# Transposes of the identity added ahead of turnings in a three-layer scan kernel on one core

## The chip, the core and the metric

The kernel runs on one core of a Trainium2 chip. The core has five engines that run side by side and wait for each other on semaphores: TensorE (PE; its weight loads are listed apart as PEld), VectorE (DVE), ScalarE (ACT), GpSimd (POOL) and SyncE (SP, which starts DMA transfers). The metric is the device time of one execution in microseconds; several executions are timed and their median is compared.

TensorE's clock has two levels here. The profile prints the granted clock as a share of full speed: 1.00 is 2.4 GHz, 0.50 is 1.2 GHz.

## The reference

Tokens are 2 batches of 1024, each with 128 features. Four residual blocks follow one another: a Mamba block, a product with the signs of a 128x128 matrix, a gated linear recurrence, and the product with the signs again. Each starts with a layer norm. The Mamba block takes most of the work:

```python
def _L0_attn_a_ref(x, ...):
    xr = x @ in_proj_w + in_proj_b
    x_in, res = (xr[..., :D_INNER], xr[..., D_INNER:])          # D_INNER = 256
    xc = silu(conv_b + sum(xp[:, k:k + l, :] * conv_w[k] for k in range(4)))
    d_raw, Bm, Cm = jnp.split(xc @ x_proj_w + x_proj_b, 3, axis=-1)   # 16 states each
    delta = softplus(d_raw @ dt_proj_w + dt_proj_b)
    dA = exp(delta[..., None] * A)
    dBx = (delta * xc)[..., None] * Bm[:, :, None, :]
    # per token: h = dA_t * h + dBx_t ; y = sum over the 16 states of h * c_t
    y = ys + xc * D_skip
    return y * silu(res) @ out_proj_w + out_proj_b

x = x + _L0_attn_a_ref(_layernorm(x), ...)
x = x + ffn(_layernorm(x))          # ffn: einsum('bsi,oi->bso', x, sign(weight))
x = x + _L0_attn_b_ref(_layernorm(x), ...)
x = x + ffn(_layernorm(x))
```

## The kernel before

The 2048 tokens are cut into 4 chunks of 512 (`NCH`), and the scan takes one of the 16 states of one chunk at a time: 64 steps, numbered `s`. A step is a pipeline through four engines.

- ScalarE makes `bxT`, the input product delta * xc * B with tokens on the partitions (four instructions, line 786), and `dA`, the decay (two halves, line 796). In step 8 of each chunk GpSimd makes `bxT` instead, and in step 0 the product `bxd` needs no turning.
- TensorE turns `bxT` into a PSUM bank `bx` (helper `turn`, line 1101): eight 128x128 transposes, four for each half of the 256 channels. The 60 turned products are counted by `t`; half h of product t goes to bank `(2 * t + h) % 3`, which must first have been read by the scan of the half that held it. The helper `claim` puts that wait down.
- VectorE runs the recurrence over the 512 tokens of each half (line 1071) from `dA` and `bx` into `hst`.
- GpSimd multiplies `hst` with the replicated C row into `hC` (line 586), and TensorE turns `hC` back and adds it up in `yT` (line 1281). GpSimd may run four steps ahead of those turnings (`hC` has four buffers).

Stage 1 (norm, input products `xc`, `res`, the projection `proj` into `pj`, delta, `u`) of the chunks to come and stage 2 (all that follows the scan) of the chunk that is done are laid between the steps. Two tables, `S1` and `S2`, give each task its half step, and every engine runs its tasks in that one order; nothing overtakes on an engine. `bTp` is the turning of `pj` (line 1175), after which ScalarE copies the B columns out as `bT` (line 686); `uTp0` is the first half of the turning of `u` (line 1193). The stage tasks use the PSUM banks `side0` to `side2` in rotation, so that a task may find its bank still unread. In the parts `S1_PARTS`, number 2 is chunk 1 and number 3 is chunk 2.

`keep_warm` is there already: the entries of `WARM` use it in the first chunk and in the tail. It transposes the identity into the first 128 columns of a bank, n times. What it writes is overwritten by the task that owns the bank.

Of the kernel before, what the change touches and what calls it, by code (L numbers as in the profile page):

```python
# [18 lines left out]
N_BXT, N_BX, N_BXD, N_DA, N_H, N_HC, N_BREP, N_XC = 4, 3, 1, 6, 4, 4, 1, 3  # L19
# [33 lines left out]
def by_pool(s):  # L53

    return s % NS in BY_POOL
# [12 lines left out]
def turned_before(s):  # L68

    return s - direct_before(s)  # L70
# [95 lines left out]

WARM = dict(xlnp=24, xc=4, proj=(0, 6), dt=(10, 6), op=0, xsp=34, wo=8)


# [3 lines left out]
def build(nc, x, in_w, in_b, conv_w, conv_b, xp_w, xp_b, dt_w, dt_b, a_log, d_skip, op_w, op_b,  # L175
# [6 lines left out]
    with ctx:  # L182
# [84 lines left out]
        bx = [ps(f"bx{i}") for i in range(N_BX)]  # L267
# [3 lines left out]
        def bank_plan():  # L271
# [48 lines left out]
        bxT_done, bxT_pool, bx_ready, bxd_done, dA_done, scan_done, hc_done, hcv_done, red_done = (  # L320
            sem(n) for n in "bxT_done bxT_pool bx_ready bxd_done dA_done scan_done hc_done hcv_done red_done".split())
# [764 lines left out]
        def _(pe):  # L1086
            read_out = {}

            def claim(bank, reader):

                if bank.name in read_out:
                    pe.wait_ge(*read_out[bank.name])
                read_out[bank.name] = reader
                return bank
# [9 lines left out]
            def keep_warm(bank, n):  # L1104


                for i in range(n):
                    nc.tensor.transpose(bank[:, 0:128], ident[:, :], ident[:, :])  # L1108
# [17 lines left out]
            def stage1(p, now):  # L1126
                c, j0, j1 = S1_PARTS[p]
                t0, t1, n = 128 * j0, 128 * j1, 128 * (j1 - j0)
                if "xlnp" in now:
                    bank = claim(plan["1", p, "xlnp"], (s_xlnT, p + 1))  # L1130
                    if p == 0:
                        keep_warm(bank, WARM["xlnp"])
                        vbank = claim(bx[0], (s_vec, 1))
                        pe.wait_ge(ld_vec, N_LD_VEC)
                        nc.tensor.transpose(vbank[:, 0:R_END], vrows[:, :], ident[0:R_END, 0:R_END]).then_inc(s_vps, 1)
                    normalised(pe, p)
                    turn(bank, xln[:, j0:j1, :], s_xlnp)
                    if p == 0:
                        keep_warm(bx[1], WARM["xc"])
                for h in range(H):  # L1140
                    if f"xc{h}" in now:
                        bank = claim(plan["1", p, f"xc{h}"], (s_xh[h], p + 1))
                        pe.wait_ge(s_xlnT, p + 1)
                        pe.wait_ge(s_wtap, h + 1)
                        for t in range(KC):
                            last = nc.tensor.matmul(bank[:, 0:n], wtap[:, t, h * 128:(h + 1) * 128],  # L1146
                                                    xlnT[:, t0 + t:t1 + t], start=(t == 0), stop=(t == KC - 1))
                            if t == 0 and t0 == 0 and c % HPB == 0:

                                pe.wait_ge(s_corr, 1)  # L1150
                                pe.wait_ge(s_early, 2)
                                nc.tensor.matmul(bank[:, 0:KC - 1], cw3[:, h * 128:(h + 1) * 128], early[:, :],
                                                 start=False, stop=False)
                        last.then_inc(s_xcp[h], 1)
                    if f"res{h}" in now:
                        bank = claim(plan["1", p, f"res{h}"], (s_rh[h], p + 1))
                        pe.wait_ge(s_xlnT, p + 1)
                        pe.wait_ge(ld_win, 16)
                        nc.tensor.matmul(bank[:, 0:n], win[:, DI + h * 128:DI + (h + 1) * 128],
                                         xlnT[:, KC - 1 + t0:KC - 1 + t1], start=True, stop=True).then_inc(s_resp[h], 1)  # L1160
                if "proj" in now:
                    bank = claim(plan["1", p, "proj"], (s_pj, p + 1))
                    if c == 0:
                        keep_warm(bank, WARM["proj"][p])
                    pe.wait_ge(s_xc, p + 1)
                    pe.wait_ge(ld_xp, N_LD_XP)
                    for h in range(H):
                        last = nc.tensor.matmul(bank[0:3 * NS, 0:n], xpw[:, h, :], xc[:, c % N_XC, h, t0:t1], start=(h == 0),
                                                stop=(h == H - 1))
                    last.then_inc(s_projp, 1)  # L1170
                if "bTp" in now:
                    bank = claim(plan["1", p, "bTp"], (s_bT, p + 1))
                    pe.wait_ge(s_pj, p + 1)
                    for j in range(j0, j1):
                        last = nc.tensor.transpose(bank[:, (j - j0) * 3 * NS:(j - j0 + 1) * 3 * NS], pj[:, j * 128:(j + 1) * 128],
                                                   ident[0:3 * NS, 0:3 * NS])
                    last.then_inc(s_bTp, 1)
                for h in range(H):
                    if f"dt{h}" in now:
                        bank = claim(plan["1", p, f"dt{h}"], (s_abs[h] if c else s_relu[h], p + 1))  # L1180
                        if c == 0 and h == 0:
                            keep_warm(bank, WARM["dt"][p])
                        pe.wait_ge(s_pj, p + 1)
                        nc.tensor.matmul(bank[:, 0:n], dtw[:, h * 128:(h + 1) * 128], pj[0:NS, t0:t1], start=True,
                                         stop=True).then_inc(s_dtp[h], 1)
                for q in range(j0 // 2, j1 // 2):
                    if f"uTp{q}" in now:
                        bank = claim(plan["1", p, f"uTp{q}"], (s_uT, 2 * c + q + 1))
                        pe.wait_ge(s_u, p + 1)
                        for j in range(2):  # L1190
                            for h in range(H):
                                t = (2 * q + j) * 128
                                last = nc.tensor.transpose(bank[:, j * DI + h * 128:j * DI + (h + 1) * 128],
                                                           u[:, h, t:t + 128], ident[:, :])
                        last.then_inc(s_uTp, 1)
                if p == 0 and "uTp0" in now:
                    bank = claim(bx[2], (s_fft, 1))
                    pe.wait_ge(s_fctr, 1)
                    nc.tensor.transpose(bank[:, 0:D], ffw[:, :], ident[:, :]).then_inc(s_fps, 1)

            def stage2(p, now):
# [12 lines left out]
                if "op" in now:  # L1214
                    bank = claim(plan["2", p, "op"], (s_x1, p + 1))
                    if c == NCH - 1 and j0 == 0:
                        keep_warm(bank, WARM["op"])
                    pe.wait_ge(s_yg, H * (p + 1))
# [40 lines left out]
            def step(s, half):  # L1259
                if half == 0 and 0 <= s < STEPS and not direct(s):  # L1260
                    t = turned_before(s)
                    if by_pool(s):
                        pe.wait_ge(bxT_pool, by_pool_before(s) + 1)
                    else:
                        pe.wait_ge(bxT_done, t - by_pool_before(s) + 1)
                    for h in range(H):
                        bank = claim(bx[(2 * t + h) % N_BX], (scan_done, 2 * s + h + 1))
                        turn(bank, bxT[:, t % N_BXT, :, h * 128:(h + 1) * 128], bx_ready)
                r = s - LAG
                if half == 1 and 0 <= r < STEPS:  # L1270


                    c, n = r // NS, r % NS
                    multiplied(pe, r)
                    for q in range(2):
                        if n == 0:
                            claim(yT[q], (s_yev, 2 * c + q + 1))
                        for j in range(2):
                            for h in range(H):
                                t = (2 * q + j) * 128  # L1280
                                last = nc.tensor.matmul(yT[q][:, j * DI + h * 128:j * DI + (h + 1) * 128],  # L1281
                                                        hC[:, r % N_HC, h, t:t + 128], ident[:, :], is_transpose=True,
                                                        start=(n == 0 and j == 0 and h == 0),
                                                        stop=(n == NS - 1 and j == 1 and h == H - 1))
                    last.then_inc(red_done, 1)
# [26 lines left out]
```

## Time and profile before

| | |
|---|---|
| median of 3 runs | 325.87 us (325.55 to 328.27) |
| profiled execution, its own time | 329.51 us |
| its span, first to last instruction | 327.8 us |
| mean granted TensorE clock in it | 0.938 |
| busy: PE, PEld, DVE, ACT, POOL | 271.0, 208.0, 273.0, 269.7, 253.7 us |

The profiled execution took 3.64 us more than the median of the timed ones, and 1.7 us of its time lie outside the span. Its stretches are numbered by the time from the span's start. TensorE's busy time includes the time that matmuls are in its pipeline, so it does not say how near the engine is to its peak.

### The profile page before, as it was taken

The page shows a single profiled execution, that of the slowest core. Times are in us where ns is not written, and L with a number is a line of the kernel's source. Part 1 is how long each engine was busy: PE and PEld are TensorE (multiplying, and loading weights), DVE is VectorE, ACT ScalarE, POOL GpSimd, SP SyncE. Part 2 cuts the span into 40 slices and gives each one's busy share as a digit, 9 for nine tenths or more (in the row PEclk, how much of TensorE's full clock was granted, in tenths as well). Part 3 has the DMA queues.
Part 4 walks back from the last instruction along what each step waited for, and adds up shares of the span by engine and source line. Part 5 has one row for each costly group of instructions (what it writes and reads, how often), then busy time and mean ns, then how long its engine had stood idle before and what let it go on. Part 6 is the DMA issues. An engine that isn't in the chain of part 4 may idle for free. (4 is left out here: it accounts for less than half of the span.)

```text
span 327.8 us, 5277 instructions
## 1 busy us (share of the span) xinstructions
PE 271.0 (83%) x1650; PEld 208.0 (63%) x1650; DVE 273.0 (83%) x433; ACT 269.7 (82%) x545; POOL 253.7 (77%) x231
## 2 busy tenths in 40 slices
PE   5998597674999788689899998678876896997984
PEld 5764343574967666566567795545565885766873
DVE  2738839599896999489999999867899999997796
ACT  1179989999999898999999989988999896643250
POOL 2433369899999798899869989999998997942532
PEclk9899879798799999589999998998997999999999
DMA  7405200304303302303003304003123024000002
GB/s 217 131 4 184 112 0 0 131 0 155 112 32 130 126 3 58 113 0 115 15 9 121 128 5 145 23 0 130 31 98 126 5 58 136 2 0 0 3 2 64
DMA packets 9487, 22.32 MB, mean 68 GB/s; under 512 B 1322, under 2 KB 6420, under 8 KB 7412
## 3 DMA queue, kind: packets, MB, share of 16 engines
q1 hardware_dynamic: 9172, 21.20, 19.2%
q10 hardware_dynamic: 288, 0.79, 0.8%
q8 instruction: 13, 0.21, 0.3%
q14 instruction: 14, 0.11, 0.1%
HBM read 20.68 MB, written 1.31 MB: 67 GB/s over the span
## 5 line engine op out<-in xcount | busy, mean ns | idle before, releaser
L586 POOL TENSOR_TENSOR hC<-hst,crep 128x512 f32<-128x512 f32 x124 | 176.4, 1452 | 20.4 <-DVE hst L1071 13.2
L786 ACT ACTIVATE bxT<-uT,bT 128x256 f32<-128x256 f32 x224 | 95.0, 498 | 0.0
L1101 PE MATMUL bx<-ident,bxT 128*128 128x128 f32 x480 | 69.7, 289 | 24.7 <-ACT bxT L786 17.7
L796 ACT ACTIVATE dA<-delta,aneg 128x512 f32<-128x512 f32 x128 | 84.7, 713 | 0.0
L1101 PEld LDWEIGHTS bx<-ident,bxT 128*128 128x128 f32 x480 | 57.2, 148 | 41.8 <-ACT bxT L786 27.1
L1071 DVE TENSOR_TENSOR_SCAN hst<-dA,hst,bx 128x512 f32<-128x512 f32 x60 | 73.0, 1263 | 11.4 <-ACT dA L796 5.5
L1071 DVE TENSOR_TENSOR_SCAN hst<-dA,bx 128x512 f32<-128x512 f32 x60 | 69.3, 1201 | 14.2 <-PE bx L1101 10.1
L1281 PE MATMUL yT<-ident,hC 128*128 128x128 f32 x512 | 70.7, 285 | 1.2 <-ACT ysb L737 1.1
L1281 PEld LDWEIGHTS yT<-ident,hC 128*128 128x128 f32 x512 | 62.4, 148 | 6.5 <-issue 4.0
L1207 PE MATMUL side<-xT,wkg 128*128 128x512 f32 (+1 forms) x64 | 29.8, 578 | 3.6 <-ACT xT L719 1.8
L1146 PE MATMUL side<-xlnT,wtap 128*128 128x512 f32 (+1 forms) x64 | 26.9, 562 | 0.0
L475 POOL TENSOR_SCALAR ve<-mv 128x4 f32<-128x4 f32 (+1 forms) x19 | 4.3, 225 | 28.5 <-DVE mv L860 27.8
L478 POOL TENSOR_TENSOR rstd<-ve,powers 128x4 f32<-128x4 f32 (+2 forms) x19 | 20.3, 1066 | 1.6
L857 DVE BATCH_NORM_STATS2 st<-xt 128x6 f32<-128x128 f32 x64 | 14.2, 281 | 5.4 <-DMA xt<-in_L_attn_a_x_dram 4.9
L1146 PEld LDWEIGHTS side<-xlnT,wtap 128*128 128x128 f32 x64 | 12.7, 208 | 8.9 <-issue 8.1
L1207 PEld LDWEIGHTS side<-xT,wkg 128*128 128x128 f32 x64 | 11.1, 198 | 10.5 <-issue 7.3
L514 POOL TENSOR_TENSOR delta<-scc,delta 128x1024 f32<-128x1024 f32 (+1 forms) x4 | 8.8, 2197 | 10.3 <-DVE delta L909 10.3
L719 ACT ACTIVATE xT<-side 128x512 f32<-128x512 f32 (+1 forms) x10 | 5.5, 547 | 13.4 <-PE side L1101 13.4
L600 ACT ACT_TABLE_LOAD x9 | 11.5, 1283 | 2.0 <-PEq L1302 1.7
L1108 PE MATMUL side<-ident 128*128 128x128 f32 x78 | 10.9, 301 | 1.6 <-POOL ident L461 1.6
L1108 PEld LDWEIGHTS side<-ident 128*128 128x128 f32 x78 | 10.0, 157 | 2.2 <-POOL ident L461 1.6
L1114 PE MATMUL side<-opw,yg 128*128 128x128 f32 x56 | 8.2, 305 | 3.4 <-issue 3.4
(184 smaller groups left out, 410.1 us busy)
## 6 DMA issues: line engine op xcount, KB each, us to landing
crep<-bc_scr SPq DMA_DIRECT2D x16, 1024.0 KB, 4.9
xt<-in_L_attn_a_x_dram SPq DMA_DIRECT2D x4, 256.0 KB, 3.8
brep<-bc_scr SPq DMA_DIRECT2D x4, 256.0 KB, 3.2
out_dram<-xt SPq DMA_DIRECT2D x3, 256.0 KB, 2.3
crep<-in_L_attn_a_conv_w_dram ACTq DMA_DIRECT2D x1, 512.0 KB
wkg<-in_L_attn_b_W_ugg_dram SPq DMA_DIRECT2D x1, 384.0 KB, 4.2
win<-_L_attn_a_in_proj_w_dram ACTq DMA_DIRECT2D x1, 256.0 KB, 3.4
out_dram<-xt SPq DMA_DIRECT2D x2, 128.0 KB, 1.8
```

What stands on the lines that cost most here:

```text
L478: nc.gpsimd.tensor_tensor(rstd[i][:, 0:n, j0:j1], ve[i][:, 0:n, j0:j1], powers[:, 0:n, j0:j1], ALU.pow).then_inc(s_rstd[norm_place(i)], 1)
L586: nc.gpsimd.tensor_tensor(hC[:, s % N_HC, h], states(s)[:, h], crep[:, q % N_CREP, s % PER_CREP, :], ALU.mult).then_inc(hc_done, 1)
L600: act.preload_act_table_set(name)
L786: last = nc.scalar.activation(bxT[:, t % N_BXT, j, :], uT[:, par, j, :], ACT.Copy, scale=bT[:, par, j, n:n + 1])
L796: nc.scalar.activation(dA[:, s % N_DA, h, :], delta[:, par, h, :], ACT.Exp, scale=aneg[:, h, n:n + 1]).then_inc(dA_done, 1)
L857: nc.vector.bn_stats(st[i][:, j, :], src[:, j, :]).then_inc(s_bst[norm_place(i)], 1)
L1071: nc.vector.tensor_tensor_scan(out=states(s)[:, h, :], data0=dA[:, s % N_DA, h, :], data1=src, initial=0.0 if first else kept(s, h), op0=A ...
L1101: last = nc.tensor.transpose(bank[:, j * 128:(j + 1) * 128], src[:, j, :], ident[:, :])
L1108: nc.tensor.transpose(bank[:, 0:128], ident[:, :], ident[:, :])
L1146: last = nc.tensor.matmul(bank[:, 0:n], wtap[:, t, h * 128:(h + 1) * 128], xlnT[:, t0 + t:t1 + t], start=(t == 0), stop=(t == KC - 1))
L1207: nc.tensor.matmul(bank[:, 0:t1 - t0], wkg[:, lo:lo + 128], xT[:, t0:t1], start=True, stop=True).then_inc(ready[h], 1)
L1281: last = nc.tensor.matmul(yT[q][:, j * DI + h * 128:j * DI + (h + 1) * 128], hC[:, r % N_HC, h, t:t + 128], ident[:, :], is_transpose=True ...
```

## The change

Numbers of identity transposes are given for 14 of the 60 turned products, for the turning of `pj` of chunk 2 and for the turning of `u` of chunk 1: 96, 16 and 10, together 122. At the 14 places TensorE claims the bank of the product's first half, transposes the identity into it, and only then waits for `bxT`. At the other two the transposes stand between the claim of the bank and the wait for `pj` or `u`. Only TensorE's queue changes; the other engines have the same instructions in the same order.

```diff
+WARM_STEPS = {5: 14, 6: 5, 9: 5, 10: 10, 19: 5, 20: 5, 29: 4, 39: 5, 41: 14, 42: 5, 43: 5, 44: 6, 48: 5, 55: 8}
+WARM_BT, WARM_UT = {3: 16}, {2: 10}
 WARM = dict(xlnp=24, xc=4, proj=(0, 6), dt=(10, 6), op=0, xsp=34, wo=8)
...
                 if "bTp" in now:
                     bank = claim(plan["1", p, "bTp"], (s_bT, p + 1))
+                    keep_warm(bank, WARM_BT.get(p, 0))
                     pe.wait_ge(s_pj, p + 1)
...
                         bank = claim(plan["1", p, f"uTp{q}"], (s_uT, 2 * c + q + 1))
+                        if q == 0:
+                            keep_warm(bank, WARM_UT.get(p, 0))
                         pe.wait_ge(s_u, p + 1)
...
                     t = turned_before(s)
+                    if t in WARM_STEPS:
+                        keep_warm(claim(bx[2 * t % N_BX], (scan_done, 2 * s + 1)), WARM_STEPS[t])
                     if by_pool(s):
                         pe.wait_ge(bxT_pool, by_pool_before(s) + 1)
                     else:
                         pe.wait_ge(bxT_done, t - by_pool_before(s) + 1)
                     for h in range(H):
-                        bank = claim(bx[(2 * t + h) % N_BX], (scan_done, 2 * s + h + 1))
+                        bank = bx[(2 * t + h) % N_BX]
+                        if h or t not in WARM_STEPS:
+                            claim(bank, (scan_done, 2 * s + h + 1))
                         turn(bank, bxT[:, t % N_BXT, :, h * 128:(h + 1) * 128], bx_ready)
```

In the rows of order, `x3` is a count and the names behind "waits" are semaphores: `scan_done` counts VectorE's scans, `bxT_done` ScalarE's input products, `s_xlnT` ScalarE's copies of the turned norm output, `s_pj` its copies of the projection, `s_abs1` its reading of the second delta product, `s_u` VectorE's `u`, and `hc_done` GpSimd's products. TensorE's queue before, from product 10 to the turning of `u` of chunk 1:

```order
L1101 MATMUL bx2<-ident,bxT 128x128 [waits scan_done,bxT_done]
L1101 MATMUL bx2<-ident,bxT 128x128 x3
L1101 MATMUL bx0<-ident,bxT 128x128 [waits scan_done]
L1101 MATMUL bx0<-ident,bxT 128x128 x3
L1193 MATMUL side2<-ident,u 128x128 [waits s_u,s_abs1]
L1193 MATMUL side2<-ident,u 128x128 x3
```

The same piece of TensorE's queue now (its lines count two more from the top of the file, and up to nine more further down):

```order
L1110 MATMUL bx2<-ident 128x128 [waits scan_done]
L1110 MATMUL bx2<-ident 128x128 x9
L1103 MATMUL bx2<-ident,bxT 128x128 [waits bxT_done]
L1103 MATMUL bx2<-ident,bxT 128x128 x3
L1103 MATMUL bx0<-ident,bxT 128x128 [waits scan_done]
L1103 MATMUL bx0<-ident,bxT 128x128 x3
L1110 MATMUL side2<-ident 128x128 [waits s_abs1]
L1110 MATMUL side2<-ident 128x128 x9
L1198 MATMUL side2<-ident,u 128x128 [waits s_u]
L1198 MATMUL side2<-ident,u 128x128 x3
```

Ten transposes now stand ahead of the wait for `bxT_done`, and ten ahead of the wait for `s_u`; the waits for the banks have moved onto the first of each.

TensorE's queue before, from product 23 to the turning of `pj` of chunk 2 (bank `side2`) and the next turning of `hC`:

```order
L1101 MATMUL bx1<-ident,bxT 128x128 [waits scan_done,bxT_done]
L1101 MATMUL bx1<-ident,bxT 128x128 x3
L1101 MATMUL bx2<-ident,bxT 128x128 [waits scan_done]
L1101 MATMUL bx2<-ident,bxT 128x128 x3
L1175 MATMUL side2<-ident,pj 128x48 [waits s_pj,s_xlnT]
L1175 MATMUL side2<-ident,pj 128x48 x3
L1281 MATMUL yT0<-ident,hC 128x128 [waits hc_done]
```

The same piece now:

```order
L1103 MATMUL bx1<-ident,bxT 128x128 [waits scan_done,bxT_done]
L1103 MATMUL bx1<-ident,bxT 128x128 x3
L1103 MATMUL bx2<-ident,bxT 128x128 [waits scan_done]
L1103 MATMUL bx2<-ident,bxT 128x128 x3
L1110 MATMUL side2<-ident 128x128 [waits s_xlnT]
L1110 MATMUL side2<-ident 128x128 x15
L1178 MATMUL side2<-ident,pj 128x48 [waits s_pj]
L1178 MATMUL side2<-ident,pj 128x48 x3
L1290 MATMUL yT0<-ident,hC 128x128 [waits hc_done]
```

Sixteen transposes now stand between the wait for `s_xlnT`, which frees the bank, and the turning of `pj`.

## Rows read from the trace of the kernel before

**Rows 1.** Stretches: length, busy us (count) by engine, granted clock, DMA share, GB/s.
```profile
47.00:260.00 213.00, 175.87 (x1105) 135.90 (x1105) 186.38 (x224) 204.61 (x403) 195.14 (x148) 0.93 0.20 70
```
**Rows 2.** The same view: stretches at half clock, and one at full clock.
```profile
38.72:45.55 6.83, 6.08 (x14) 3.49 (x15) 2.86 (x3) 6.83 (x15) 6.83 (x6) 0.50 0.00 0
...
79.68:86.51 6.83, 5.60 (x27) 5.63 (x28) 6.26 (x6) 6.83 (x16) 6.83 (x5) 0.50 0.12 42
86.51:107.42 20.91, 20.91 (x133) 15.65 (x131) 16.63 (x14) 19.26 (x40) 20.71 (x16) 1.00 0.29 101
130.88:141.12 10.24, 7.42 (x36) 6.57 (x35) 5.12 (x5) 10.12 (x20) 9.03 (x14) 0.50 0.30 101
...
219.63:223.04 3.41, 3.41 (x4) 1.38 (x5) 3.38 (x4) 1.82 (x2) 3.41 (x2) 0.50 0.36 113
```
**Rows 3.** TensorE's timeline: start, length, operation, [idle before, who ended it]; identity transposes.
```profile
8.79 1.06 PE L1108 MATMUL bx<-ident 128*128 128x128 f32 x4
...
20.19 1.31 PE L1108 MATMUL yT<-ident 128*128 128x128 f32 x10
```
**Rows 4.** Who waited for whom over the span: us in total, times, longest.
```profile
PE bx L1101 <- ACT bxT L786: 17.7, 14, 2.9
PE bx L1101 <- DVE hst L1071: 6.9, 10, 1.5
```
**Rows 5.** TensorE's timeline, 78 to 107 us.
```profile
78.00 1.09 PE L1101 MATMUL bx<-ident,bxT 128*128 128x128 f32 x8 [1.81 <-ACT bxT L786]
80.91 1.08 PE L1193 MATMUL side<-ident,u 128*128 128x128 f32 x4 [1.82 <-DVE u L932]
81.79 1.91 PE L1281 MATMUL yT<-ident,hC 128*128 128x128 f32 x8
...
90.65 1.04 PE L1101 MATMUL bx<-ident,bxT 128*128 128x128 f32 x8
...
106.38 1.04 PE L1281 MATMUL yT<-ident,hC 128*128 128x128 f32 x8
```
**Rows 6.** ScalarE's timeline, the same stretch.
```profile
87.55 1.69 ACT L786 ACTIVATE bxT<-uT,bT 128x256 f32<-128x256 f32 x4
...
107.46 1.09 ACT L737 ACTIVATE ysb<-yT 128x512 f32<-128x512 f32 x2 [1.59 <-PE yT L1281]
```
**Rows 7.** VectorE's and GpSimd's timelines behind it.
```profile
106.24 2.45 DVE L1071 TENSOR_TENSOR_SCAN hst<-dA,hst,bx 128x512 f32<-128x512 f32 x2 [2.64 <-PE bx L1101]
...
113.23 2.52 POOL L586 TENSOR_TENSOR hC<-hst,crep 128x512 f32<-128x512 f32 x2 [2.23 <-DVE hst L1071]
```
**Rows 8.** TensorE's timeline at the turning of `pj` of chunk 2.
```profile
135.19 0.66 PE L1175 MATMUL side<-ident,pj 48*128 48x48 f32 x4 [2.82 <-ACT xlnT L635]
135.78 1.97 PE L1281 MATMUL yT<-ident,hC 128*128 128x128 f32 x8
```
**Rows 9.** ScalarE's timeline there.
```profile
134.54 0.60 ACT L635 ACTIVATE xlnT<-side 128x512 f32<-128x512 f32 x1
...
138.16 0.21 ACT L686 ACTIVATE bT<-side 128x64 f32<-128x64 f32 x1
```
**Rows 10.** GpSimd's timeline there.
```profile
137.92 1.28 POOL L586 TENSOR_TENSOR hC<-hst,crep 128x512 f32<-128x512 f32 x1 [0.49 <-PE yT L1281]
...
141.62 2.37 POOL L520 TENSOR_TENSOR delta<-delta,sca 128x1024 f32<-128x1024 f32 x1
```
**Rows 11.** VectorE's timeline there.
```profile
143.18 1.28 DVE L1071 TENSOR_TENSOR_SCAN hst<-dA,hst,bx 128x512 f32<-128x512 f32 x1 [0.71 <-PE bx L1101]
144.37 1.92 DVE L926 TENSOR_TENSOR delta<-delta,scd 128x1024 f32<-128x1024 f32 x1
```
**Rows 12.** TensorE's timeline at product 39.
```profile
202.12 0.68 PE L1101 MATMUL bx<-ident,bxT 128*128 128x128 f32 x4 [0.99 <-DVE hst L1071]
```
**Rows 13.** ScalarE's timeline, 221 to 224 us.
```profile
221.72 0.60 ACT L729 ACTIVATE tgi<-side 128x512 f32<-128x512 f32 x1 [0.86 <-PE side L1207]
223.32 0.60 ACT L729 ACTIVATE kb<-side 128x512 f32<-128x512 f32 x1 [1.00 <-PE side L1207]
```

## Prediction

> **What bounds the kernel now.** I read the busy times by stretch first. From 47 to 260 us ScalarE is busy 204.61 of 213.00 us, GpSimd 195.14 and VectorE 186.38 [rows 1]. No engine alone sets the time: ScalarE has 8.4 us of idle time there, and anything that saves TensorE's time shows in the end only where TensorE was what ScalarE, GpSimd or VectorE waited for. The second thing to see is the clock, 0.93 of full speed on average in this stretch [rows 1]. It comes as full speed with stretches at half speed between [rows 2]. The third is TensorE's own waits: 17.7 us in 14 waits for ScalarE's `bxT`, and 6.9 us in 10 waits for VectorE's scans [rows 4]. The first kind is a wait for data, the second a wait for a bank; that difference decides below, because the change fills a bank only after it has claimed it.
>
> So the questions are which half-clock stretches have cost anything, which of them the new transposes take away, and where these transposes do not lie in a wait.
>
> **What one transpose costs.** Ten transposes of the identity at full clock took 1.31 us, four at half clock 1.06 us [rows 3]. The last of a row takes about 0.27 us at full clock and 0.42 at half (an estimate from the same two rows, with equal spacing). That leaves (1.31 - 0.27) / 9 = 0.115 us each at full clock, and (1.06 - 0.42) / 3 = 0.213 us at half. All 122 together are 14.0 us of TensorE's time at full clock.
>
> **The 12 places that wait for data** (products 5, 6, 9, 10, 19, 20, 29, 41 to 44, and `u` of chunk 1). The numbers fit into the waits: at product 10 ten transposes (1.15 us) against a wait of 1.81 us, at `u` another ten against 1.82 us [rows 5]. I cost them at nothing, and the wait hides them; if it were gone, product 10 would come up to 1.15 us later.
>
> What they give is clock. After the two waits of 1.81 and 1.82 us the clock is at half from 79.68 to 86.51 us [rows 2, 5]. TensorE is busy for 5.60 us of that stretch, and from 86.51 to 107.42 it does not stop for a moment (20.91 of 20.91 us) [rows 2]: it has fallen behind and works off a queue, up to the turnings of `hC` at 106.38 [rows 5] that ScalarE had waited 1.59 us for [rows 6]. VectorE had waited 2.64 us for a turned product there, GpSimd 2.23 us behind VectorE [rows 7]. With twenty more transposes in 76 to 80 us the clock should stay up.
>
> How much earlier would that queue be done? Half of the 5.60 us, 2.8 us, is the top. But TensorE would soon have caught up with ScalarE: the product that it turns at 90.65 [rows 5] is ready at 87.55 + 1.69 = 89.24 us [rows 6]. So it can gain 90.65 - 89.24 = 1.4 us at most from there on, less about 0.1 for the wait itself. I take **1.3 us**, which the 1.59, 2.64 and 2.23 us of the other three can all follow. The ends are 0 (the clock falls somewhere else instead) and 1.4.
>
> A rule of the Trainium skill speaks against this. First the row: from 80.91 to 86.51 us TensorE does nothing but turnings, and behind them the clock is at 1.00 [rows 2, 5]. The Trainium skill (TensorE: Matmul & The Clock Gate, Part 4: PE-mode transpose) says that transposes do not count as activity in the way matmuls do and that the full clock does not engage for them. By it this gain would be 0; the trace disagrees.
>
> **The turning of `pj` of chunk 2.** This wait of 2.82 us is not for `pj`. The wait is for ScalarE's `xlnT` copy [rows 8], which ends at 134.54 + 0.60 = 135.14 us [rows 9] and frees bank `side2`. The order of the new kernel has the same semaphore on the first of the sixteen transposes. They start where the wait ends, and push back all that stands behind them on TensorE: the turning of `pj`, then the turnings of `hC`. The clock is at half there, 130.88 to 141.12 [rows 2]. Step by step, in the times of the old trace:
> - The sixteen take 16 x 0.213 = 3.4 us at half clock, 135.19 to 138.6.
> - `pj` then takes about 0.5 us, and eight turnings of `hC`, the clock being up again by then, 1.04 us as at 106.38 [rows 5] in place of 1.97 [rows 8]. They end at about 140.1 us. Before they ended at 135.78 + 1.97 = 137.75.
> - GpSimd waited for just these, 0.49 us until 137.92 [rows 10]. It now goes on 2.3 us later, and so does its delta, which ended at 141.62 + 2.37 = 143.99.
> - VectorE's next delta needs that. VectorE was free for it only at 143.18 + 1.28 = 144.46 [rows 11], so 0.4 us are absorbed and it loses **1.9 us**. ScalarE's `bT`, at 138.16 [rows 9], waits for `pj` until 139.1, about 1 us, inside that loss.
>
> The ends: if the sixteen ran at full clock (1.8 us), with 0.4 for `pj`, the turnings would end at 138.4, GpSimd would lose 0.7 and VectorE 0.3. If the clock stays at half for all of it, they end at 141.1, and VectorE loses 2.9 us. I take 1.9 because the wait ahead is as long as before and nothing new is done in it, so that the transposes start at half clock as the turning of `pj` did.
>
> **The other places that wait for a bank** (products 39, 48 and 55). At 39 the wait was 0.99 us for a scan [rows 12], so five transposes come behind it, 0.6 to 1.1 us. The turned halves lie in their banks some time before VectorE reaches them, and I cost these three at nothing; without that cover 39 alone would cost up to 1.1 us.
>
> **The sum.** 329.51 - 1.3 + 1.9 = 330.1 us against the profiled execution. That one is 3.64 us above the median of the timed runs, and these spread over 2.7 us by themselves. Which waits bring the clock down in a given run, one trace does not show. I apply the difference to the median: 325.87 + 0.6 = **326.5 us**, no change. For this kernel 1% (3.3 us) is about what a measurement can tell from no change.
>
> **Rivals.**
> - *The sixteen alone count (slower).* In the runs that make the median the stretch at 80 us may not be at half clock, or its gain is lost again before 130 us. Then 1.9 to 2.9 us stand alone: 327.8 to 328.8. It decides from the point at which TensorE's gain ahead of 130 us is under 1 us. For it: the wait at 135.19 is certain, since it is a bank's; the gain is not. Against it: 1.59 us of ScalarE's idle time that can go. A further us, from product 39 or from GpSimd and VectorE in each other's way, would bring it beyond 329.1.
> - *The clock gains more than I count (faster).* ScalarE also waited 0.86 and 1.00 us for products at half clock at 221 and 223 us [rows 13]. No transposes were added in the 4 us before, but a shift of the work could move this fall as well. With 1.3 + 1.86 us gained and 0.3 lost the time is 325.87 - 2.9 = 323.0. Against it: the half-clock stretch from 38.72 [rows 2] lies ahead of every added transpose and stays.
> - *The change does not do what it says.* Transposes of the identity leave the clock alone. Then no gain, the sixteen and all behind them at half clock: 325.87 + 2.9 = 328.8. Against it: the rise at 86.51. (The Trainium skill's rule in Part 4: PE-mode transpose of TensorE: Matmul & The Clock Gate would make this the case.)
>
> **How the numbers follow.** Forecast, the two nearly cancel (-1.0 to +1.6 us about no change): 0.52. The sixteen alone: 0.25, of which about 0.12 beyond 1%. More clock gain: 0.18, of which 0.10 beyond 1%, since it takes all gains at once and some luck. No effect on the clock: 0.05, half of it beyond 1%. So faster 0.10, slower 0.16 with a little for what I have not seen, same 0.74. The range reaches from the faster rival, 323.0, to the end of the slower one, 328.8, and 0.3 us further on both sides, which the lowest timed run lies from the median: 322.7 to 329.1.
>
> **What would show it.** In the profile of the changed kernel: full clock from 76 to 90 us, and ScalarE's wait of 1.59 us for `ysb` down to about 0.3; sixteen identity transposes that begin where the `xlnT` copy ends, take over 3 us, and a GpSimd wait for `yT` behind them of over 2 us in place of 0.49; the fall of the clock at 38.7 us still there. I am wrong if the sixteen lie inside the wait after all, if the clock still falls near 80 us, or if ScalarE's wait at 107 us stays although it does not.

## The result, and the profile after

The changed kernel is **slower**. Timed in turns on the same chip it took 330.76 us in the median of 13 runs (328.44 to 336.54), the kernel before 328.27 us in the median of 13 (325.29 to 331.01). The ratio is 1.0095, with a 95% interval from 1.0064 to 1.0126: 3.1 us lost, where no change was forecast. The 325.87 us that the forecast starts from is the median of three of those runs; ten more put the kernel before 2.4 us higher. The ratios here and below leave out runs that lie over 1.5% above the fastest of their kernel (2 of 13 of either kernel here, but 5 and 6 of 12 for the versions `only80` and `again80`), and the medians hold all runs.

The profiled execution took 333.43 us, with a span of 331.7 us, against 329.51 and 327.8 before; these two executions lie 2.7 and 1.2 us above the medians. Near 80 us the clock did what was forecast, and the time went the other way. The view of stretches (length, busy us with counts of PE, PEld, DVE, ACT and POOL, then the granted clock, DMA share, GB/s) has for 47 to 260 us, and for the stretch that was at half clock before:

```profile
47.00:260.00 213.00, 180.21 (x1178) 139.87 (x1179) 187.20 (x212) 200.55 (x396) 189.24 (x143) 0.95 0.19 70
...
79.68:86.51 6.83, 6.04 (x52) 5.33 (x50) 6.83 (x7) 6.83 (x16) 6.83 (x6) 1.00 0.15 56
```

The clock of the 213 us rises from 0.93 to 0.95, that of 79.68 to 86.51 us from 0.50 to 1.00; but ScalarE is busy for 4 us less and GpSimd for 6 us less than in [rows 1]. Something makes them wait. To find where, I took from both traces the end of VectorE's scan in each step and subtracted, after minus before. Scan s is that of step s; negative is earlier than before:

```
step        5      9     15     16     18     21     23     25     27     46     47     63
us      -2.40  -2.37  -3.56  +1.39  +0.07  +1.62  +1.64  +2.12  +5.02  +5.06  +3.38  +3.91
```

There are two jumps upward: 5.2 us from step 15 to step 21, and 3.4 us from step 23 to step 27.

**The first jump, near 91 us.** Ahead of it all goes as forecast. TensorE's timeline (start, length, engine, line, operation, count, [idle before, who ended it]) has the fills of product 10 and of the turning of `u`, and waits of 0.72 and 0.65 us where 1.81 and 1.82 stood [rows 5] (the view begins at 74 us and leaves out the first transpose of product 10):

```profile
73.78 1.15 PE L1110 MATMUL bx<-ident 128*128 128x128 f32 x9
75.65 1.09 PE L1103 MATMUL bx<-ident,bxT 128*128 128x128 f32 x8 [0.72 <-ACT bxT L788]
76.58 1.25 PE L1110 MATMUL side<-ident 128*128 128x128 f32 x10
78.48 0.66 PE L1198 MATMUL side<-ident,u 128*128 128x128 f32 x4 [0.65 <-DVE u L934]
```

Then VectorE reaches step 16, the first of chunk 1, whose input `bxd` needs no turning. VectorE's and GpSimd's timelines of the changed kernel there:

```profile
90.71 8.28 DVE L1073 TENSOR_TENSOR_SCAN hst<-dA,hst,bxd 128x512 f32<-128x512 f32 x2
...
89.31 7.42 POOL L588 TENSOR_TENSOR hC<-hst,crep 128x512 f32<-128x512 f32 x6
97.89 2.17 POOL L588 TENSOR_TENSOR hC<-hst,crep 128x512 f32<-128x512 f32 x1 [1.16 <-DVE hst L1073]
```

and the same two groups of the kernel before:

```profile
94.15 3.45 DVE L1071 TENSOR_TENSOR_SCAN hst<-dA,hst,bxd 128x512 f32<-128x512 f32 x2
...
91.88 9.26 POOL L586 TENSOR_TENSOR hC<-hst,crep 128x512 f32<-128x512 f32 x6
```

The two scans take 8.28 us in place of 3.45. Taken singly, it is the first half: 7.10 us, from 90.71 to 97.81, against 1.31 before. No wait is shown, the instruction itself is long. All that it had to wait for was there before it began: the last input, `dA`, ended at 90.51 us, `bxd` at 89.34, and GpSimd's product of step 12, which frees its `hst` buffer, at 87.00. GpSimd ran six products (steps 13 to 15) back to back from 89.31 us on, 1.24 us each, until it had none left and waited for this very scan (1.16 us). In the kernel before GpSimd paid instead, a little: six products in 9.26 us, two of them 2.19 us long. What the scan held back is late in turn: TensorE for the scan's bank, VectorE for TensorE, GpSimd (a wait of 3.72 us for `yT`), and ScalarE's `ysb`, whose wait was to go from 1.59 us [rows 6] to 0.3 and became 5.51:

```profile
100.22 0.65 PE L1103 MATMUL bx<-ident,bxT 128*128 128x128 f32 x4 [3.10 <-DVE hst L1073]
...
107.86 2.45 DVE L1073 TENSOR_TENSOR_SCAN hst<-dA,hst,bx 128x512 f32<-128x512 f32 x2 [4.19 <-PE bx L1103]
...
109.07 1.08 ACT L739 ACTIVATE ysb<-yT 128x512 f32<-128x512 f32 x2 [5.51 <-PE yT L1290]
```

Part of this jump is clock again. Behind TensorE's wait of 3.10 us the granted clock is 0.50 from 101.09 to 104.51 us, a fall that the kernel before does not have. From step 18 to step 21, behind that stretch, 1.55 us of the 5.2 are lost. `nobt` and `only80` below also have a fall there and lose the same 1.5 us; in `btinside` the scan is held for 6.10 us, TensorE waits only 2.16, the clock stays up, and the whole jump is 2.5 us.

**The second jump, near 140 us,** is at the sixteen. They begin where the `xlnT` copy has ended (136.55 + 0.60 us), at half clock, as forecast. TensorE, then GpSimd and VectorE behind it, which answer to [rows 8, 10 and 11]:

```profile
137.20 3.67 PE L1110 MATMUL side<-ident 128*128 128x128 f32 x16 [2.61 <-ACT xlnT L637]
140.81 0.66 PE L1178 MATMUL side<-ident,pj 48*128 48x48 f32 x4
141.40 1.39 PE L1290 MATMUL yT<-ident,hC 128*128 128x128 f32 x8
...
142.96 1.28 POOL L588 TENSOR_TENSOR hC<-hst,crep 128x512 f32<-128x512 f32 x1 [3.50 <-PE yT L1290]
...
146.65 2.36 POOL L522 TENSOR_TENSOR delta<-delta,sca 128x1024 f32<-128x1024 f32 x1
...
149.04 2.28 DVE L928 TENSOR_TENSOR delta<-delta,scd 128x1024 f32<-128x1024 f32 x1 [1.35 <-POOL delta L522]
```

GpSimd waits 3.50 us for `yT` in place of 0.49, VectorE 1.35 us for GpSimd's delta, and ScalarE's `bT` waits 1.22 us. Not all of the jump is the sixteen's: VectorE is 0.5 us later at step 25 (2.12 against 1.64 us), whose scans end at 136.32 us, before the first of the sixteen starts.

### The profile page after: what moved, and what is told of

Same layout as the page of the kernel before. It is cut to its first block and busy times, and to the rows that moved or that the text cites. A ratio compares the mean times of both kernels' runs of the same rounds, so it can differ in the third digit from the quotient of the medians.

```text
span 331.7 us, 5505 instructions
## 1 busy us (share of the span) xinstructions
PE 278.0 (84%) x1772; PEld 215.0 (65%) x1772; DVE 279.2 (84%) x433; ACT 270.3 (81%) x545; POOL 252.3 (76%) x231
## 3 DMA queue, kind: packets, MB, share of 16 engines
HBM read 20.68 MB, written 1.31 MB: 66 GB/s over the span
## 5 line engine op out<-in xcount | busy, mean ns | idle before, releaser
L1103 PE MATMUL bx<-ident,bxT 128*128 128x128 f32 x480 | 67.8, 282 | 17.8 <-ACT bxT L788 10.1
L1103 PEld LDWEIGHTS bx<-ident,bxT 128*128 128x128 f32 x480 | 54.7, 143 | 33.5 <-ACT bxT L788 15.1
L1290 PE MATMUL yT<-ident,hC 128*128 128x128 f32 x512 | 67.6, 277 | 1.2 <-ACT ysb L739 1.1
L1290 PEld LDWEIGHTS yT<-ident,hC 128*128 128x128 f32 x512 | 59.4, 143 | 6.5 <-issue 4.3
L1212 PE MATMUL side<-xT,wkg 128*128 128x512 f32 (+1 forms) x64 | 28.2, 550 | 5.2 <-ACT xT L721 2.0
L1148 PE MATMUL side<-xlnT,wtap 128*128 128x512 f32 (+1 forms) x64 | 25.7, 540 | 0.0
L1110 PE MATMUL side<-ident 128*128 128x128 f32 x104 | 16.3, 322 | 4.2 <-ACT xlnT L637 2.6
L1110 PEld LDWEIGHTS side<-ident 128*128 128x128 f32 x104 | 14.8, 169 | 5.2 <-ACT xlnT L637 3.0
L1110 PE MATMUL bx<-ident 128*128 128x128 f32 x100 | 13.8, 278 | 2.1 <-DVE hst L1073 2.1
L1110 PEld LDWEIGHTS bx<-ident 128*128 128x128 f32 x100 | 11.7, 144 | 4.5 <-DVE hst L1073 4.0
```

Of the source, the lines that this page charges most:

```text
L1103: last = nc.tensor.transpose(bank[:, j * 128:(j + 1) * 128], src[:, j, :], ident[:, :])
L1212: nc.tensor.matmul(bank[:, 0:t1 - t0], wkg[:, lo:lo + 128], xT[:, t0:t1], start=True, stop=True).then_inc(ready[h], 1)
```

## The experiments

Three theories were put against each other. *The sixteen alone:* they are the whole loss, and the other fills give about 1 us. *The held scan:* the sixteen cost, and besides, the fills near 80 us change the times so that VectorE's scan of step 16 is held behind GpSimd's products. *Every fill costs:* the transposes at all 14 places take time. Each version below was timed 12 times and profiled once.

**1. Without the sixteen, and the sixteen alone.** First `nobt`, then `onlybt`:

```diff
-WARM_BT, WARM_UT = {3: 16}, {2: 10}
+WARM_BT, WARM_UT = {}, {2: 10}
```
```diff
+WARM_STEPS = {}
+WARM_BT, WARM_UT = {3: 16}, {}
```

> The changed kernel without the sixteen transposes ahead of the turning of pj; all other fills stay. Theory S (the sixteen are the whole loss, the other fills give about 1 us): 0.3 to 0.8% faster than before, some 325.5 to 327 us where before takes 328; no GpSimd wait over 1 us for yT behind the turning of pj. Theory V (the sixteen cost 3 us, but the earlier work near 90 us also puts VectorE's scan of step 16 beside GpSimd's products, where it took 7.10 us in place of 1.31, and that happens in most executions): 0 to 1% slower than before, and the scan of step 16 takes over 5 us in this profile too. Theory F (the fills at the 14 places cost TensorE time that reaches the end): slower than before by 0.3% or more, without a long scan at step 16.

> Only the sixteen transposes ahead of the turning of pj are added to the kernel before. Theory S: 0.9 to 1.2% slower than before (3.0 to 3.7 us), with the GpSimd wait for yT behind it at 3 us or more. Theory V: the same 3 us, 0.9 to 1.1% slower, and step 16's scan at 1.3 us as before. Theory F: half of the loss or less, 0.2 to 0.5% slower.

Measured: 1.0031 (0.9994 to 1.0068) without them, 1.0078 (1.0045 to 1.0111) with them alone. The sixteen alone lose 0.78% (2.6 us) of the 0.95%, and taking them out gives back 0.64%, a difference of two ratios that is uncertain by about half a per cent. In both profiles with them VectorE falls 3.4 us back from step 23 to step 27; without them 0.3 (`nobt`) and 0.7 (`rest`, experiment 5). So 2.7 to 3.1 us of the 3.4 are theirs. But `nobt` doesn't become faster than before: its scan of step 16 took 7.15 us, and VectorE lost 5.2 us there. That speaks against the sixteen alone.

**2. The fills near 80 us alone** (products 9 and 10 and the turning of `u`), twice: `only80` and `again80`.

```diff
+WARM_STEPS = {9: 5, 10: 10}
+WARM_BT, WARM_UT = {}, {2: 10}
```

> Only the fills at products 9 and 10 and ahead of the turning of u of chunk 1 (5, 10 and 10). Theory S: the clock stays up near 80 us, ScalarE's wait for ysb near 107 us falls under 0.5 us, 0.2 to 0.5% faster than before. Theory V: no change to 1% slower, with step 16's scan over 5 us in the profile and ScalarE's wait for ysb over 3 us. Theory F: no change, 0 to 0.2% slower.

> The fills at products 9 and 10 and ahead of the turning of u alone, a second time, to see whether the scan of step 16 is held again and how far the times spread. If the held scan belongs to these fills: above 5 us again, some 5 us from step 15 to step 21 against the kernel before, runs up to 333 us and a ratio of 0.998 to 1.004. If it came by chance in the first four profiles: about 1.3 to 2.4 us, and a ratio of 0.995 to 0.997.

Measured: 0.9991 (0.9946 to 1.0037) and 0.9985 (0.9936 to 1.0033), with wide spreads, 324.85 to 333.14 and 325.00 to 332.52 us, and medians of 328.88 and 329.33 us against 327.70 and 328.31 us before. The two profiles show why. In the first (333.14 us) the scan took 7.09 us and VectorE fell 5.2 us back between steps 15 and 21; in the second (326.04 us) it took 2.18 us and nothing was lost. VectorE's and GpSimd's timelines of the first:

```profile
93.88 8.26 DVE L1073 TENSOR_TENSOR_SCAN hst<-dA,hst,bxd 128x512 f32<-128x512 f32 x2
...
92.47 7.42 POOL L588 TENSOR_TENSOR hC<-hst,crep 128x512 f32<-128x512 f32 x6
```

and of the second:

```profile
90.56 4.33 DVE L1073 TENSOR_TENSOR_SCAN hst<-dA,hst,bxd 128x512 f32<-128x512 f32 x2
...
89.17 12.96 POOL L588 TENSOR_TENSOR hC<-hst,crep 128x512 f32<-128x512 f32 x9
```

The same program can thus go either way, and the expectation of a held scan in `again80` was missed. Where the two engines take turns, two scans take 4.33 us and the two products beside them 2.2 us each; where they don't, the products run at 1.24 and the scan stands still. The scan is held in 4 of 5 profiles with these fills and with GpSimd left as it is (the changed kernel, `nobt`, `only80`, `btinside` below; not in `again80`), and in none of the three without them (before, `onlybt`, `rest` below).

**3. GpSimd made to wait for that scan.** The held scan is only inferred so far. To take it away, GpSimd waits, ahead of its product of step 14, for the end of the scan of step 16. The data of all products stays the same; GpSimd only starts some of them later. The wait was put into the kernel before (`before16`), the changed kernel (`after16`) and the version with the fills near 80 us alone (`only80_16`, and a second time `again16`):

```diff
+                if half == 0 and s == 14:
+                    pool.wait_ge(scan_done, 2 * 16 + 2)
                 if 0 <= s < STEPS and not by_vector(s):
```

> Control: the kernel before, with one wait added on GpSimd: ahead of its products of step 14 it waits until VectorE has scanned both halves of step 16. Theory V (with the added transposes VectorE's scan of step 16 is held behind GpSimd's products; in the kernel before it is not): no gain here, within 0.4% of before, since the scan took 1.3 and 2.2 us there. If it is held in most executions of the kernel before too, this is 0.5 to 1.5% faster than before.

> The changed kernel with the same wait on GpSimd. Theory V: the scan of step 16 takes 1.2 to 1.4 us, ScalarE's wait for ysb near 107 us is gone, and the kernel is 1 to 1.6% faster than the changed kernel, so between 0.7% faster and the same as before; the 3.4 us behind the sixteen stay. Theory S (the sixteen are the whole loss): still 0.7 to 1% slower than before.

> The wait on GpSimd, and only the fills at products 9 and 10 and at u of chunk 1. Theory V: 0.4 to 1% faster than before, the scan of step 16 at 1.2 to 1.4 us. If the gain of the clock near 80 us does not reach the end: the same as before within 0.3%.

> The same with GpSimd's wait for the scan of step 16, a second time. If this version beats the kernel before: 0.994 to 0.999 with a scan of 1.3 us and no run above 330 us. If the first 0.9966 was luck of the runs: 0.999 to 1.003.

Measured: before 1.0009 (0.9972 to 1.0045), so the wait by itself shows no gain; the changed kernel 1.0047 (1.0019 to 1.0075) in place of 1.0095; the fills near 80 us 0.9966 (0.9934 to 0.9998) and 0.9963 (0.9922 to 1.0004), both with a median of 325.94 us and no run above 328.26. VectorE's and GpSimd's timelines of `only80_16`:

```profile
90.70 2.43 DVE L1075 TENSOR_TENSOR_SCAN hst<-dA,hst,bxd 128x512 f32<-128x512 f32 x2
...
93.21 8.66 POOL L590 TENSOR_TENSOR hC<-hst,crep 128x512 f32<-128x512 f32 x7 [2.43 <-DVE hst L1075]
```

Both scans are done in 2.43 us, GpSimd waits 2.43 us, and VectorE loses nothing between steps 15 and 21 (0.1 us; 0.4 in `after16`). That shows the held scan as a cause. Its size in the timed runs is less sure: 0.48 of the 0.95% that the change lost, again a difference of two ratios, uncertain by about 0.4%. `again80` and `again16`, timed together on one chip, differ by 3.4 us in the median (329.33 and 325.94). The theory of the held scan had expected more, `after16` no slower than before and `only80_16` at least 0.4% faster; it took the loss of one profile for that of every execution.

**4. Twelve transposes inside the wait in place of sixteen behind it** (`btinside`; with GpSimd's wait `inside16`). The bank of product 24 is free at this time, so it is claimed first and filled while `pj`'s bank is still being read:

```diff
-WARM_BT, WARM_UT = {3: 16}, {2: 10}
+WARM_BT, WARM_UT = {3: (24, 12)}, {2: 10}
+CLAIMED = set(WARM_STEPS) | {24}
...
+                    if p in WARM_BT:
+                        t, n = WARM_BT[p]
+                        k = t // 15 * NS + t % 15 + 1
+                        keep_warm(claim(bx[2 * t % N_BX], (scan_done, 2 * k + 1)), n)
                     bank = claim(plan["1", p, "bTp"], (s_bT, p + 1))
-                    keep_warm(bank, WARM_BT.get(p, 0))
...
-                        if h or t not in WARM_STEPS:
+                        if h or t not in CLAIMED:
```

> As the changed kernel, but twelve transposes go into the bank of product 24, which is free, ahead of the claim of pj's bank, so that they lie in the wait of 2.8 us; the sixteen are gone. Theory S: 0.5 to 1% faster than before, the clock back up earlier than without any fill there, GpSimd's wait for yT under 0.5 us. Theory V: within 0.3% of the kernel that has no fill at pj, 0 to 1% slower than before. Theory F: slower than before by 0.3% or more.

> The wait on GpSimd, and the twelve transposes inside the wait at pj in place of the sixteen behind it. Theory V: 1 to 1.7% faster than before (the 3.4 us of the sixteen and 4 to 5 us of the held scan gone, the clock's gain near 80 us kept). Theory F (the fills at the 14 places cost time): not faster than before by more than 0.3%.

Measured: 1.0048 (1.0007 to 1.0088), and with GpSimd's wait 0.9987 (0.9959 to 1.0015). TensorE's timeline of `btinside`:

```profile
131.95 2.77 PE L1111 MATMUL bx<-ident 128*128 128x128 f32 x12
134.76 0.66 PE L1182 MATMUL side<-ident,pj 48*128 48x48 f32 x4
```

The twelve fill the wait, `pj` follows without one, and the jump between steps 23 and 27 is gone (-0.1 us). So the place behind a claimed bank cost more than the number did; sixteen were not tried in the free bank. With both causes taken out the loss is gone, but `inside16` is not 1 to 1.7% faster, as the theory of the held scan had it.

**5. What remains: the other fills, and the best of all.** `rest` has only the fills at the 12 products other than 9 and 10; `best16` has the fills near 80 us, the twelve and GpSimd's wait.

```diff
+WARM_STEPS = {5: 14, 6: 5, 19: 5, 20: 5, 29: 4, 39: 5, 41: 14, 42: 5, 43: 5, 44: 6, 48: 5, 55: 8}
+WARM_BT, WARM_UT = {}, {}
```
```diff
+WARM_STEPS = {9: 5, 10: 10}
+WARM_BT, WARM_UT = {3: (24, 12)}, {2: 10}
...
```

> Kept are the fills at products 5, 6, 19, 20, 29, 39, 41 to 44, 48 and 55 alone (81 transposes); those at 9 and 10, ahead of the turning of u and ahead of the turning of pj are left out. The theory that two places make the whole loss (the sixteen, and VectorE's scan of step 16 held beside GpSimd once the fills near 80 us move it): these fills cost nothing, the scan of step 16 takes about 1.3 us, the fall of the clock at 219.6 us is gone, and the time is 0.994 to 1.000 of the kernel before, the lower end if the 1.7 us that the changed kernel won back there come whole. The theory that fills cost time wherever they stand: 1.002 to 1.004, by what the version with all but the sixteen lay above before.

> Fills at products 9 and 10 and ahead of the turning of u, twelve transposes into a free bank ahead of the claim of pj's bank, and GpSimd's wait for the scan of step 16; the other 81 transposes are left out. The two-places theory: as the version without the twelve, 0.9966, and up to 1 us better if the clock after 140 us rises earlier: 0.993 to 0.998. The theory that the other fills cost: also about 0.9966, and 0.2% below the same version with all fills, which stood at 0.9987. If the twelve cost something by themselves: 0.998 to 1.002.

Measured: 1.0027 (0.9988 to 1.0066) and 0.9981 (0.9945 to 1.0017). The first is the number that "every fill costs" gave, but its interval holds 1 as well. Its trace shows no place of loss that belongs to its fills: from step 5 to 25 VectorE's ends lie within 0.1 us of those of `onlybt`, except at steps 6 to 9, where `rest` is 0.6 us earlier. Both lose 0.8 us at step 25 against the kernel before, `onlybt` without any fill so far. From step 27 to 63 `rest` gains 1.2 us, as `best16` does (1.2) without any of these fills. Whether they cost one or two tenths of a per cent stays open.

`best16` is not faster than `only80_16`, and 0.9981 would also fit twelve transposes that cost something. Its profile, 1.6 us longer than that of `only80_16`, shows another reason ahead of them: GpSimd held a second instruction of VectorE, whose two inputs also lie in SBUF, the delta at 74 us. VectorE's and GpSimd's timelines of `best16`:

```profile
74.01 4.74 DVE L931 TENSOR_TENSOR delta<-delta,scd 128x1024 f32<-128x1024 f32 x1
...
66.43 11.24 POOL L591 TENSOR_TENSOR hC<-hst,crep 128x512 f32<-128x512 f32 x9
```

The delta ends 1.1 us after GpSimd's row of products (78.75 against 77.67 us), as the held scan did in the changed kernel (97.81 against 96.73). In `only80_16` it took 2.27 us, and of the 14 profiles only `best16` and `inside16` (4.27 us) have it above 2.3. VectorE loses 1.5 us there net, since the instruction behind it is 1.0 us shorter. GpSimd's wait for the scan of step 16 does not guard that place, so what the twelve give stays open.

The fastest version is `only80_16` with its second timing `again16`, 0.34 and 0.37% below the kernel before; the two intervals end at 0.9998 and 1.0004.

## Why the prediction was wrong

**The clock near 80 us: right.** Of the profiles with the fills near 80 us, all 10 are at full clock from 68 to 100 us; in all 4 without them (before, `before16`, `onlybt`, `rest`) a stretch at half clock begins between 78.9 and 79.7 us. Transposes of the identity do keep the clock up. The Trainium skill (TensorE: Matmul & The Clock Gate, Part 4: PE-mode transpose) says that the full clock does not engage for transposes. These fp32 traces disagree, and the rival built on that rule fails with it.

**The gain of 1.3 us: there, somewhat smaller, and then lost.** From step 5 to step 15 VectorE gains 1.2 us in the changed kernel against the profile of before. Not all of it is sure to be the clock's: from step 5 to step 21 the four profiles with these fills and nothing held (`after16`, `only80_16`, `again80`, `again16`) take 56.6 us, `before` and `before16`, at half clock for 6.8 us near 80 us, 57.5 us, but `onlybt` and `rest`, at half clock for 3.4 us, 56.8 us. With the scan of step 16 let through, the timed gain is 0.34 and 0.37%, 1.1 to 1.2 us, just at the edge of what the intervals tell from none. The step that failed is the sentence that all three other engines "can all follow", on which the term of -1.3 us rests. I took each engine's idle time at 106 to 113 us as room to gain and did not look at what stands in between: a scan with both inputs in SBUF next to a row of GpSimd products. In the profile the held scan cost 5.2 us with the fall of the clock behind it, four times the gain. In the timed runs of the changed kernel it cost less, about 1.6 us (0.48%), probably because not every execution holds the scan, as the profile of `again80` did not. The forecast had named the sign: ScalarE's wait at 107 us stayed although the clock did not fall near 80 us. The forecast names "GpSimd and VectorE in each other's way" in a rival, priced at one us and with no place.

**The sixteen: right in mechanism, and 1.9 us were too few.** They start at the bank's release, at half clock, and go through GpSimd to VectorE's delta, as written. The measured loss is 2.6 to 3.1 us in the profiles (3.4 in the changed kernel and in `onlybt` less what `nobt` and `rest` lose there without them; 2.6 in `after16`), and 2.1 to 2.6 us in the timed pairs (0.64 and 0.78%). Term by term in the changed kernel, from the start that VectorE's lateness at step 23 (1.64 us) would give:
- the wait ended 0.37 us later, 137.20 against 135.19 + 1.64; without the sixteen this was 0.27 as well (`nobt`, 137.00 with 1.54), so it is hardly theirs.
- The sixteen took 3.61 us up to `pj`, forecast 3.4.
- `pj` took 0.59, forecast 0.5; the eight turnings of `hC` 1.39, forecast 1.04, since the clock came back within them and not ahead of them (the half-clock stretch ends at 142.1).
- Together GpSimd is 3.4 us late (142.96 against 137.92 + 1.64), forecast 2.3. VectorE takes up 0.4, as forecast, and then its delta runs 2.28 us in place of 1.92 [rows 11]. Why is not shown: `hC` products of GpSimd lay beside it in the kernel before as well.

So the sizes were each a little short, and all on the same side; the upper end of 2.9 us was the better guess.

**The fills that wait for data, and product 39: nothing to see,** as forecast. At 39 five transposes stand behind a wait of 0.91 us, and VectorE's ends don't move between steps 27 and 46 (+0.04 us).

**The clock falls at 38.7 and 219.6 us.** The first was to stay; it went, and VectorE is 2.4 us ahead at step 5. But `onlybt`, which changes nothing before 130 us, is ahead by the same 2.4 us, and a profile with fills had half clock from 38.9 to 42.3 us (`again16`). So it is a difference between executions, and the change did not make it. The 1.7 us gained at step 47, where the fall at 219.6 us is gone, also come in `only80`, which has no fill within 100 us of it: the fall moved to 207.0 us, where VectorE loses nothing. The two together hide 4.1 of the 8.6 us that the profile lost in its two jumps.

**The sum.** Against the profiled execution of before: 2.4 us gained by chance and 1.2 from step 5 to 15, 5.2 lost from step 15 to 21 and 3.4 from step 23 to 27, 1.7 gained and 0.5 lost near 225 us, 0.1 in the small steps between: +3.9, which is the +3.92 of the two times. In the timed runs the terms are 2.6 us for the sixteen, 1.6 for the held scan and a gain of 1.1: +3.1 in place of the forecast +0.6. Of the 4.3 us between the forecast 326.5 and the measured 330.76 us, 2.4 are the kernel before itself, whose median of three runs was low by luck.

## What to carry to other kernels

Filler work behind a claimed bank is not inside the wait: it starts when the wait is over, and it starts at the clock that the wait left. Put it into a bank that is already free, as the twelve were. And when one engine is made earlier, look downstream for the first place where two other engines share something; a gain of 1 us moved a scan next to a row of GpSimd's products, and a wait on GpSimd's side let the gain through. That wait guards one place; the delta at 74 us was held without it.

## What the runs showed of the hardware

A VectorE instruction can be held by GpSimd for far longer than one GpSimd instruction. Of the scans of step 16, whose inputs all lie in SBUF, those that took turns with GpSimd lasted 2.1 to 2.4 us, those alone 1.25 to 1.31 us, and those held 6.1 to 7.15 us, through four or five products that followed each other without a gap. A VectorE product of two SBUF inputs, the delta at 74 us, was held as well: 4.27 and 4.74 us in two profiles, 1.94 to 2.27 in twelve. The Trainium skill (SBUF — State Buffer, Who interferes with whom) says that a VectorE instruction with two SBUF inputs contends with a GpSimd instruction that reads SBUF. The trace agrees, and adds that the turn isn't always passed on when an instruction ends. What decides it is open: in `again80` and in the changed kernel the scan began 0.17 us after the start of a product, and it was held for one product in the first and for five in the second.
